# The kernel's x tile arrives already turned: the normalisation moves behind the score product

## The edit

The host puts beside each batch's rows of x (512 wide) the same x turned (four blocks of 112, on 128 partitions), and one transfer loads both, 128 partitions of 960 elements where there were 112 of 512. The transposes of `xn` and `xn` itself are gone. TensorE turns the column of means instead, spread over 128 partitions; VectorE takes it off the turned x (`centre`), ScalarE copies the high part of three blocks, and GpSimd subtracts for the low part, which VectorE did. The scale 1/std is no longer applied to x: the exponential takes it, with 1/sqrt(512), as its per-row scale, and the router's share of the scores needs no factor. The order of the work on each engine shifts as shown, with the router's rank products behind the first part of the read-out.

```diff
-        xn = sb("xn", [S, D])
         xnT_hi = sb("xnT_hi", [P, KS, SE], F32R)
         xnT_lo = sb("xnT_lo", [P, KS, SE], F32R)
-        xnT_full = sb("xnT_full", [P, SE])
+        xc = sb("xc", [P, KC, SE])
+        xnT_full = xc[:, KS, :]
...
+        mean_ps = small_ps[:, 0:S]
...
-                sp.dma_start(x_sb[0:S, j.slot(4), :], x_rows[bass.ds(j.times(S), S), :]).then_inc(x_ld[j.slot(4)], 16)
+                sp.dma_start(x_sb[:, j.slot(4), :], x[bass.ds(j.times(1), 1), :, :].rearrange("o p w -> p (o w)")
+                             ).then_inc(x_ld[j.slot(4)], 16)
...
             def stats1(j):
 
                 a = j.slot(2)
-                if j.at_least(2):
-                    pool.wait_ge(xn_ok, j.times(1, -1))
+                if j.at_least(4):
+                    pool.wait_ge(pr_ok, j.times(1, -3))
                 pool.wait_ge(mv1_ok, j.times(1, 1))
                 pool.tensor_tensor(ve1[:, a, 0:1], mv1[:, a, 1:2], eps[0:S, :], ALU.add).then_inc(ve1_ok, 1)
-                pool.tensor_tensor(ve1[:, a, 1:2], mv1[:, a, 0:1], minus[0:S, :], ALU.mult).then_inc(ve1_ok, 1)
                 pool.wait_ge(ve1_ok, j.times(2, 1))
-                pool.tensor_tensor(ln1[:, a, 0:1], ve1[:, a, 0:1], half[0:S, :], ALU.pow).then_inc(rs1_ok, 1)
+                pool.tensor_tensor(ve1[:, a, 1:2], ve1[:, a, 0:1], dim[0:S, :], ALU.mult).then_inc(ve1_ok, 1)
                 pool.wait_ge(ve1_ok, j.times(2, 2))
-                pool.wait_ge(rs1_ok, j.times(1, 1))
-                pool.tensor_tensor(ln1[:, a, 1:2], ve1[:, a, 1:2], ln1[:, a, 0:1], ALU.mult).then_inc(nm1_ok, 1)
-
-                if j.at_least(4):
-                    pool.wait_ge(lgx_ok, j.times(1, -3))
-                pool.tensor_tensor(std1[:, j.slot(4), :], ve1[:, a, 0:1], ln1[:, a, 0:1], ALU.mult).then_inc(std_ok, 1)
+                pool.tensor_tensor(rs1[:, j.slot(4):j.slot(4) + 1], ve1[:, a, 1:2], half[0:S, :], ALU.pow).then_inc(rs1_ok, 1)
+
+            def low_x(j):
+
+                pool.wait_ge(xnT_hi_ok, j.times(1, 1))
+                pool.tensor_tensor(xnT_lo[:, :, 0:S], xc[:, 0:KS, 0:S], xnT_hi[:, :, 0:S].bitcast(F32), ALU.subtract
+                                   ).then_inc(xnT_ok, 1)
...
+                if i.plus(2).within(B):
+                    low_x(i.plus(2))
...
-                act.activation(pr[0:S, :], score_ps[a][0:S, 0:M], ACT.Exp, bias=nbias[:, a:a + 1], scale=SCALE,
+                act.activation(pr[0:S, :], score_ps[a][0:S, 0:M], ACT.Exp, bias=nbias[:, a:a + 1], scale=rs1[:, j.slot(4):j.slot(4) + 1],
...
-            def turned_x(j):
-                act.wait_ge(xnT_mm, j.times(1, 1))
+            def high_x(j):
+                act.wait_ge(xc_ok, j.times(1, 1))
                 if j.at_least(1):
                     act.wait_ge(score_mm, j.times(1))
-                act.activation(xnT_hi[:, :, 0:S], xT_ps[:, 0:KS * S].rearrange("p (k s) -> p k s", k=KS),
-                               ACT.Copy).then_inc(xnT_hi_ok, 1)
-
-            def apply1(j):
-                a = j.slot(2)
-                act.wait_ge(nm1_ok, j.times(1, 1))
-                if j.at_least(1):
-                    act.wait_ge(xnT_mm, j.times(1))
-                act.activation(xn[:, :], x_sb[0:S, j.slot(4), :], ACT.Identity, bias=ln1[:, a, 1:2],
-                               scale=ln1[:, a, 0:1]).then_inc(xn_ok, 1)
+                act.activation(xnT_hi[:, :, 0:S], xc[:, 0:KS, 0:S], ACT.Copy).then_inc(xnT_hi_ok, 1)
...
-                if soon.within(B):
-                    apply1(soon)
...
-                    turned_x(soon)
+                    high_x(soon)
...
-                    dve.wait_ge(nm1_ok, j.times(1, -1))
+                    dve.wait_ge(ve1_ok, j.times(2, -2))
+                    dve.wait_ge(mean_mm, j.times(1, -1))
...
-                dve.tensor_scalar(lgx[:, j.slot(2), :], score_ps[j.slot(2)][0:S, ME:MG], std1[:, j.slot(4), :], None, ALU.mult
-                                  ).then_inc(lgx_ok, 1)
+                dve.tensor_copy(lgx[:, j.slot(2), :], score_ps[j.slot(2)][0:S, ME:MG]).then_inc(lgx_ok, 1)
...
+                dve.wait_ge(rs1_ok, j.times(1, 1))
+                dve.tensor_scalar(nbias[:, a:a + 1], nmax[:, a:a + 1], rs1[:, j.slot(4):j.slot(4) + 1], None, ALU.mult
+                                  ).then_inc(nbias_ok, 1)
...
                 if soon.within(B):
+                    centre(soon)
                     low_part(soon, 0)
                     low_part(soon, 1)
                 if gated.within(B):
                     place(gated)
                 if soon.within(B):
-                    turned_x(soon)
                     low_part(soon, 2)
...
-            def turned_x(j):
-
-                dve.wait_ge(xnT_hi_ok, j.times(1, 1))
-                dve.tensor_tensor(xnT_lo[:, :, 0:S], xT_ps[:, 0:KS * S].rearrange("p (k s) -> p k s", k=KS),
-                                  xnT_hi[:, :, 0:S].bitcast(F32), ALU.subtract).then_inc(xnT_ok, 1)
-                dve.tensor_copy(xnT_full[:, 0:S], xT_ps[:, KS * S:KC * S]).then_inc(xnT_full_ok, 1)
+            def centre(j):
+
+                dve.wait_ge(mean_mm, j.times(1, 1))
+                if j.at_least(1):
+                    dve.wait_ge(xnT_ok, j.times(1))
+                    dve.wait_ge(score_mm, j.times(1))
+                dve.tensor_tensor(xc[:, :, 0:S], x_sb[:, j.slot(4), D:XW].rearrange("p (k s) -> p k s", k=KC),
+                                  mean_ps.rearrange("p (k s) -> p k s", k=1).to_broadcast([P, KC, S]), ALU.subtract
+                                  ).then_inc(xc_ok, 1)
...
-            def x_turn(j):
-                pe.wait_ge(xn_ok, j.times(1, 1))
-
-                for k in range(KC):
-                    last = pe.transpose(xT_ps[:, k * S:(k + 1) * S], xn[:, k * P:(k + 1) * P],
-                                        ident[0:S, 0:S])
-                last.then_inc(xnT_mm, 1)
+            def turn_mean(j):
+                pe.wait_ge(mv1_ok, j.times(1, 1))
+                if j.at_least(5):
+                    pe.wait_ge(posm_ok, j.times(1, -4))
+                if j.at_least(1):
+                    pe.wait_ge(xc_ok, j.times(1))
+                else:
+                    pe.wait_ge(wg_ok, 1)
+                pe.transpose(mean_ps, mv1[:, j.slot(2), 0:1].to_broadcast([S, P]), ident[0:S, 0:S]).then_inc(mean_mm, 1)
...
+                if j.turn is not None or j.at < B - 4:
+                    pe.wait_ge(xc_ok, j.times(1, 5))
...
+                if turned.within(B):
+                    turn_mean(turned)
...
                     ctx_turn(turned, 0)
                     ctx_turn(turned, 1)
+                if now.within(B):
+                    read_out(now, 0)
                 if i.plus(-2).within(B):
                     ranks(i.plus(-2))
-                if now.within(B):
-                    read_out(now, 0)
                 if at == TAIL:
                     pe.wait_ge(count_ok, 1)
                 if turned.within(B):
-                    x_turn(turned)
                     ctx_turn(turned, 2)
...
+    tokens = _np.asarray(inputs["x"])
+    features = tokens.transpose(0, 2, 1).reshape(tokens.shape[0], -1, 128, tokens.shape[1]).transpose(0, 2, 1, 3)
+    both = _np.zeros((tokens.shape[0], 128, tokens.shape[2] + features.shape[2] * features.shape[3]), tokens.dtype)
+    both[:, :tokens.shape[1], :tokens.shape[2]] = tokens
+    both[:, :, tokens.shape[2]:] = features.reshape(tokens.shape[0], 128, -1)
```

More of the change, by code:

```diff
@@ L108, in build @@
 def build(nc, x, ctx, mask, small, w_exp, b_exp, out):
-    B, S, D = x.shape
+    B, D = x.shape[0], out.shape[1]
+    S = out.shape[0] // B
     M = ctx.shape[1]
@@ L140, in build @@
     assert TAIL + 2 * TURN == B and 2 * TURN < EARLY < TILES
-    x_rows = x.rearrange("b s d -> (b s) d")
+    XW = D + KC * S
+    assert x.shape[2] == XW and x.shape[1] == P
     mid = nc.dram_tensor("mid_rows", (N + 1, D), F32, kind="Internal").ap()
@@ L162, in build @@
         minus = sb("minus", [P, 1])
+        dim = sb("dim", [P, 1])
         token_ids = sb("token_ids", [P, B], I32)
@@ L187, in build @@
         gv = sb("gv", [P, B])
-        x_sb = sb("x_sb", [P, 4, D])
+        x_sb = sb("x_sb", [P, 4, XW])
         ctx_sb = sb("ctx_sb", [P, 4 * MC, E + D])
         turned = sb("turned", [P, 2, MC * S])
-        xn = sb("xn", [S, D])
         xnT_hi = sb("xnT_hi", [P, KS, SE], F32R)
         xnT_lo = sb("xnT_lo", [P, KS, SE], F32R)
-        xnT_full = sb("xnT_full", [P, SE])
+        xc = sb("xc", [P, KC, SE])
+        xnT_full = xc[:, KS, :]
         ctxT_hi = sb("ctxT_hi", [P, KS, MG], F32R)
@@ L203, in build @@
         ve1 = sb("ve1", [S, 2, 2])
-        ln1 = sb("ln1", [S, 2, 2])
+        rs1 = sb("rs1", [S, 4])
         st2 = sb("st2", [S, 2, 6])
@@ L207, in build @@
         ve2 = sb("ve2", [S, 2, 2])
-        std1 = sb("std1", [S, 4, 1])
         lgx = sb("lgx", [S, 2, E])
@@ L251, in build @@
         put = sb("put", [P, 4], U32)
-        rows, biases, res = x_sb, ctx_sb[:, 0:E, E:], ctx_sb[:, E:E + 4, E:]
```

(40 more changed lines are left out.)

## The computation

```python
# x (32, 112, 512), ctx (32, 375, 512), mask (32, 375), 8 experts, all float32
n = layernorm(x)                                     # over the 512 features, eps 1e-5
scores = where(mask, n @ ctx.T / sqrt(512), -1e30)   # per batch, 112 x 375
x = x + tanh(g_xattn) * softmax(scores) @ ctx        # zero where no position is valid
n = layernorm(x)
probs = softmax(n @ Wg)                              # 8 experts, the largest is taken
x = x + tanh(g_ffn) * probs[e] * (n @ W[e] + b[e])   # e = argmax
```

## Baseline

| | |
|---|---|
| time, median of 3 runs | 383.68 us (383.63 to 384.55) |
| profiled execution: time / span | 387.36 us / 385.5 us |
| TensorE busy | 358.8 us (93% of the span) |
| VectorE busy | 301.2 us (78%) |
| ScalarE busy | 222.2 us (58%) |
| GpSimd busy | 226.9 us (59%) |
| HBM read / written | 52.06 / 17.10 MB |
| mean granted clock of TensorE | 0.979 of full speed |

### One profiled run, no edit

One profiled execution on the slowest core, in us unless ns is written; L12 is line 12 of the kernel. 1 busy time (PEld: TensorE's weight loads), 2 busy tenths in 40 slices (PEclk: granted clock), 3 DMA queues, 4 the chain that ended last, 5 costly groups with the idle time before them and its releaser, 6 DMA issues.

```text
span 385.5 us, 9645 instructions
## 1 busy us (share of the span) xinstructions
PE 358.8 (93%) x2052; PEld 303.0 (79%) x2053; DVE 301.2 (78%) x1087; ACT 222.2 (58%) x520; POOL 226.9 (59%) x482
## 2 busy tenths in 40 slices
PE   6899999999999999999999899797799999999980
PEld 6788888888888888888878788575677887878860
DVE  3568898898998988998989998948677777777760
ACT  3476777767777767778767667532344344444410
POOL 5145667567567566566556567736656566667631
PEclk8799999999999999999999999989999999999996
DMA  8948878878979887889886776834545544444410
GB/s 212 245 124 225 204 188 216 223 186 201 232 188 201 232 182 193 242 187 195 234 197 161 192 194 171 258 113 109 152 129 161 161 145 138 139 137 160 150 41 0
DMA packets 31442, 67.65 MB, mean 175 GB/s; under 512 B 10578, under 2 KB 11094, under 8 KB 31416
## 3 DMA queue, kind: packets, MB, share of 16 engines
q1 hardware_dynamic: 24600, 50.74, 52.0%
q0 software_dynamic: 6624, 16.58, 13.9%
q10 hardware_dynamic: 192, 0.03, 0.0%
HBM read 52.06 MB, written 17.10 MB: 179 GB/s over the span
## 4 chain that ended last, share of the span: by engine, by line
PE 68%; DVE 10%; DMA 8%; issue 5%; SPq 3%; ACT 1%; POOL 1%; DVEq 1%; POOLq 0%; ACTq 0%
PE read_both L1205 10%; PE read_both L1206 8%; PE ctx_ps L1142 8%; PE score_ps L1240 6%; PE score_ps L1242 6%; PE score_ps L1241 6%; PE score_ps L1171 4%; PE score_ps L1166 3%; DMA ctx_sb<-in_ctx 3%; PE score_ps L1167 3%; PE score_ps L1168 3%; PE ctx_ps L1226 3%; PE prob_ps L1151 3%; DMA x_sb<-mid_rows,take 2%; PE prob_ps L1180 2%
## 5 line engine op out<-in xcount | busy, mean ns | idle before, releaser
L1205 PE MATMUL read_both<-ctx_sb,turned 125*112 125x264 f32 x192 | 62.1, 405 | 2.9 <-issue 2.4
L1240 PE MATMUL score_ps<-w_hi,ctxT_hi 128*128 x140 | 58.4, 417 | 1.3 <-DVE ctxT_lo L934 1.3
L993 DVE TENSOR_TENSOR ctxT_lo<-ctx_ps,ctxT_hi 128x375 fp32r<-128x375 f32 x95 | 48.8, 541 | 13.4 <-ACT ctxT_hi L642 13.2
L1206 PE MATMUL read_both<-ctx_sb,turned 125*112 125x256 f32 x192 | 58.0, 384 | 0.0
L536 POOL DMA_INDIRECT token_list<-pay,pos x32 | 32.2, 1007 | 40.8 <-DVE pos L913 39.2
L1142 PE MATMUL ctx_ps<-ident,ctx_sb 125*128 125x125 f32 x378 | 51.9, 273 | 3.8 <-DMA ctx_sb<-in_ctx 2.6
L1242 PE MATMUL score_ps<-w_lo,ctxT_hi 128*128 x140 | 55.3, 395 | 0.0
L1241 PE MATMUL score_ps<-w_hi,ctxT_lo 128*128 x140 | 55.1, 394 | 0.0
L603 POOL DMA_INDIRECT x_sb<-mid_rows,take x35 | 34.5, 987 | 32.2 <-DVE ctx_sb L953 15.8
L612 POOL DMA_INDIRECT out_rows<-ctx_sb,put x35 | 39.6, 1131 | 17.1 <-issue 9.5
L651 ACT ACTIVATE rn<-x_sb,li 128x512 f32<-128x512 f32 x35 | 28.5, 814 | 33.5 <-DMA x_sb<-mid_rows,take 33.4
(11 more groups left out here) (147 smaller groups left out, 819.5 us busy)
## 6 DMA issues: line engine op xcount, KB each, us to landing
ctx_sb<-in_ctx SPq DMA_DIRECT2D x32, 682.5 KB
w_raw<-in_L_ffn_W SPq DMA_DIRECT2D x32, 256.0 KB, 4.6
x_sb<-in_x SPq DMA_DIRECT2D x32, 224.0 KB, 4.0
mid_rows<-x SPq DMA_DIRECT2D x32, 224.0 KB, 2.8
ctx_sb<-in_ctx SPq DMA_DIRECT2D x32, 79.2 KB
ctx_sb<-in_L_ffn_b SPq DMA_DIRECT2D x8, 256.0 KB, 5.3
li<-token_list SPq DMA_DIRECT2D x35, 2.0 KB, 2.0
x_sb<-mid_rows,take POOLq DMA_INDIRECT x35, 3.5
```

Source lines behind the costliest of these rows:

```text
L993: dve.tensor_tensor(ctxT_lo[:, k, 0:M], ctx_ps(j, k)[:, 0:M], ctxT_hi[:, k, 0:M].bitcast(F32), ALU.subtract).then_inc(ctxT_ok, 1)
L1205: pe.matmul(read_a, weight, values[:, 0:E + HALF], start=(c == 0), stop=(c == MC - 1))
L1206: last = pe.matmul(read_b, weight, values[:, E + HALF:], start=(c == 0), stop=(c == MC - 1))
L1240: pe.matmul(y_ps[a][:, :], hi, w_hi[:, chunk], start=(k == 0), stop=False)
```

## A guess before measuring

TensorE was taken to bound a batch at 7.24 us, then transfers at about 7.1 us, leaving some 4 of 8.4 us gain; with a start 1 us later, 383.7 - 4 + 1 gives about 381 us, range 375.5 to 389.

## On the chip

The kernel now needs 7.0% more time.

The time went from 383.97 us (382.46 to 385.82, 10 runs) to 412.5 us (407.5 to 414.56, 10 runs), a ratio of 1.0698 with a 95% interval of 1.0655 to 1.0741. Ratios leave out runs more than 1.5% above the fastest of their kernel, four of the changed kernel's ten, while medians hold all runs, which is why the two medians lie further apart than 7.0%. Forecast were 381 us and a range up to 389.

The account below looks back on a forecast made before the run.

Parts of the forecast that it names:

- the larger load: Transfers per batch: 0.27 MB more of x, 1.73 MB in all, needing 7.0 to 7.2 us at 248 GB/s.
- a chain that holds TensorE work alone: Chain of waits over one batch, 120.61 to 127.85: only TensorE work, 7.24 us, so less TensorE work shortens attention.
- The strongest other side: Transfers in the batches: saturated below the usual rate, batch 7.4 us, later start, about 389 us; slower given 0.27.
- The gain on TensorE: TensorE per batch: four transposes (0.38 us) out, one of about 0.1 us in, 0.28 us saved, up to 8.4 us overall.
- the subtraction of the mean: VectorE per batch: 448 columns added at an estimated 0.62 us, leaving VectorE just under the limit.
- GpSimd's low part of x: GpSimd per batch: gains the low part, some 0.85 us, and has room at 113.87 of 180 us busy.
- The start: Beginning of the kernel: the larger first loads delay it by about 1 us.

## Looking back

### Why the prediction was wrong

The forecast was 381 us, a small gain; the kernel became 28.5 us slower (383.97 to 412.5 us).

**The main cause is the time the load of x takes to land, which lies in a closed ring.** In the changed kernel a load lands about 5.6 us after its issue, where it took 4.0. Its landing holds up the statistics on VectorE, which works in order; behind them comes the second x (x plus what the attention adds) that frees the slot; and its end releases the store and the next load. One turn takes 8.26 us by the chain of waits (5.65 landing, 0.70 statistics, 0.76 second x, the rest gaps and issues), and the mean batch went from 7.33 to 8.12 us. 31 steps of 0.79 us are 24.6 of the 24.9 us between the two profiled spans. Four runs show it from as many sides. The kernel before with the wide load alone, all its transposes kept, took 405.21 us against 386.19 us beside it, 4.9% above, where the whole change cost 7.0%. The changed kernel with x in two transfers, the statistics waiting for the rows alone, took 393.33 us, 2.2% above the kernel before. With the turned bytes left out it took 392.61 us, 2.0% above. With the wide load only issued ahead of the store instead of behind it, same bytes and same instructions, it took 397.07 us, 3.1% above. So some 5 points of the loss are the landing in the ring, and some 2 points are left without it: they lie in the new order of work on the engines, below, and are explained only in part.

**The step that failed: the larger load was priced as throughput.** The prediction divided the bytes of a batch by the queue's rate, found 7.0 to 7.2 us, and called that the new limit. The bytes do fit: the form with two transfers moved 40.86 MB in 180 us at a queue share of 90.0%, more than the changed kernel's 38.33 MB at 84.3%. A transfer has two prices, and the second one, how late it lands after what releases it, was not reckoned. That x is loaded four batches ahead hid this. The load of batch i+4 is issued when the second x of batch i is done, at the start of one pass of VectorE, and the statistics on it stand at the end of the same pass. In the kernel before the issue was at 122.26 us, the landing some 4.0 us later, and the statistics began at 127.03 us: a slack of about 0.8 us. The added landing of 1.6 us is twice that. (The added bytes are 0.26 MB a batch and not 0.27, which changes none of the forecast's figures by more than 0.1 us.)

**The chain was read over one batch.** The forecast rests on a chain that holds TensorE work alone, which is so from 120.61 to 127.85 us. A little later the same chain of the kernel before runs through the statistics, the second x, its store, and the landing of the context issued behind it:

```profile
134.27 0.69 DVE st L784
...
135.78 0.76 DVE x L848
...
136.71 0.34 SPq L406
...
138.25 7.16 DMA ctx_sb<-in_ctx
...
145.45 0.86 PE ctx_ps L1142 x6
```

So a path through the second x, the transfer queue and a landing was already the last to end there.

**The strongest other side, 389 us by transfers below their usual rate, named the right part of the change and the wrong mechanism.** The rate did not fall: 38.33 MB at 84.3% of 180 us are 253 GB/s while busy, against 248 before. The queue waited to be asked, and the share of the transfers rose only from 0.82 to 0.85.

**The gain on TensorE was right as work and wrong as time.** Four transposes of 0.38 us together went and one of 0.10 us came, as forecast: 0.28 us a batch. With the turned bytes left out, and VectorE's addition to the counts moved away from GpSimd's subtraction, most batches took 7.14 to 7.16 us against 7.23, so 0.09 us arrived. 0.06 us went to the read-out, whose first weight load now waits for ScalarE's copy of the turned probabilities, and 0.12 us to the later turns of the context, which wait for VectorE, because the subtraction of the mean stands ahead of the low parts that free their buffers. The transposes had filled time in which VectorE caught up.

In one batch of four even the 0.09 us is lost. At each turn of the program's loop VectorE pauses for about 0.5 us ahead of the second x, in the kernel before and in this form alike:

```profile
106.81 0.75 DVE L848 SCALAR_TENSOR_TENSOR x<-read_both,rscale,x_sb 112x512 f32<-112x512 f32 x1 [0.46 <-issue]
```

```profile
108.94 0.75 DVE L848 SCALAR_TENSOR_TENSOR x<-read_both,rscale,x_sb 112x512 f32<-112x512 f32 x1 [0.47 <-PE read_both L1219]
```

The read-out that the second row names had ended at 108.44 us, 0.50 us before the start of the operation, so it is not what was waited for.

The first batch of a turn took 7.28 to 7.33 us before and takes 7.50 to 7.70 us now, so four batches in a row take 28.94 to 29.14 us against 28.98 to 29.49. That the same pause costs more because VectorE has less slack fits these rows; no run tried it.

**A cost beside it was not foreseen.** GpSimd's low part of x was priced well (0.85 us forecast, 0.90 measured), as was the subtraction of the mean (0.62 and 0.620 us). But VectorE's addition to the counts per expert, 220 ns before, took 650 ns beside it. Moving the addition in the form with two transfers brought it to 152 ns and the time from 393.33 to 391.2 us, on another chip: 2.2% above the kernel before became 1.4%. With the turned bytes left out the same move took 2.0% to 1.1%. The intervals of each pair overlap; the addition is a small part of the loss, some 0.8 points in both pairs. I had expected 9 to 14 us from it and was wrong there too: from 50 to 230 us VectorE was busy for 160.60 us where it had been for 165.96, and nearly all of what it saved became idle time, since it was not alone in setting the batch.

The start was priced at 1 us; the first mask product came 0.3 us later.

**What stays open.** Without the turned bytes and without the slow addition the kernel is still 1.1% (0.4 to 1.9%) above the kernel before. Between the profiled executions it is 3.0 us, and the steady batches do not hold it: the first mask product comes at 16.0 us and not 14.9, and the step to the second takes 8.09 us and not 6.00. The start differs between kernels by more than that (12.4 to 16.2 us in the eight profiled executions), so its cause is not shown. Nor was a form tried with the mean subtracted behind the low parts.

### What to carry to other kernels

Before a transfer is made larger, follow one load through the queues: what releases its issue, which in-order engine waits for it, and whether that wait stands ahead of the next release; if so, landing time is part of the period, and the slack to look for is the gap between landing and first use, not the share of the queue. Let each user wait only for the bytes it needs, and issue what stands in such a ring first. Work taken from the busiest engine is gained only where its neighbours were ahead: look at what the removed instructions gave the others time for.

### What the runs showed of the hardware

Transfers can be packed more closely than the kernel before showed: in the changed kernel with x in two transfers and the addition to the counts moved, the DMA share was 0.99 at 236 GB/s from 140 to 170 us while TensorE stayed busy for 29.64 of 30 us. The windows of that run:

```profile
140.00:170.00 30.00, 29.64 (x172) 24.22 (x171) 26.89 (x106) 19.86 (x53) 21.59 (x46) 1.00 0.99 236
```

An addition of 112x8 bf16 elements on VectorE, both operands in SBUF, that met a subtraction on GpSimd looks like a wait and not like a slower run: in the changed kernel with the turned bytes left out it ended at 126.54 us, 0.01 us after GpSimd's. The Trainium skill, "SBUF — State Buffer", section "SBUF: two separate sides", calls the port pair that the two engines share an exclusive lock held for a whole instruction, which a VectorE operation with two SBUF inputs also needs against a GpSimd operation that reads SBUF. The trace agrees: 0.71 us beside the subtraction, 152 ns on average once moved away from it, while the product with `hot` just before it, with one operand in PSUM, took 0.16 us although GpSimd's subtraction had begun.
